# Graph layers on one core: the graph layer's W loaded in halves of its row blocks at four places of the stream, GpSimd's products split with it, and x1's sums in pairs of 64 columns

## Chip, cores, metric

The kernel runs on 1 core of one Trainium2 chip. The time is device microseconds of that core. The inputs are float32, and so are the matmuls, except some of the edge work.

## The reference, cut to what matters

```python
# x: (96, 1024); wq ... wo, W: (1024, 1024); 3168 edges
q, k, v = x @ wq.T + bq, x @ wk.T + bk, x @ wv.T + bv
q2, k2, v2 = (heads(t @ w.T + b) for t, w, b in ((q, wiq, biq), (k, wik, bik), (v, wiv, biv)))
attn = softmax(q2 @ k2.T / 8 + mask)          # 16 heads, mask from the edges and their types
x1 = layernorm(x + (attn @ v2) @ wo.T + bo)
h = x1 @ W
al, ar = h @ a_l, h @ a_r                     # a: (1, 2048), its two halves
e = exp(-leaky_relu(al[src] + ar[dst], 0.1))
h_prime = segment_sum(e[:, None] * h[dst], src) / (segment_sum(e, src)[:, None] + 1e-5)
out = layernorm(x1 + elu(h_prime))
```

## The kernel before, in words

Seven weight matrices (wq, wk, wiq, wik, wv, wiv, wo) stream in as 28 tiles of 256 rows (1 MiB each; tile 4m + t is tile t of matrix m: wq 0 to 3, wk 4 to 7, wiq 8 to 11, wik 12 to 15, wv 16 to 19, wiv 20 to 23, wo 24 to 27). `raw` holds six tiles as they land, `wt` six that are transposed. A tile goes through three hands:

- **Loads.** The SP queue loads the even bands of 32 partitions (two DMAs of 256 KB a tile; four of 128 KB for a tile of wiv), in order, in a program of its own. ScalarE issues the same amount for the odd bands, from its own instruction stream: `LOADS_AT` (L79) says after the evacuation of which tile it issues which loads (L535). Both wait until the tile six before has been transposed (L291). The fourth weight, the graph layer's W (4 MiB), has a place of its own, `gat_w_sb`: `load` (L317) appends a piece g of it to the loads of the tiles in `GAT_W_AFTER` (L68). A piece is a quarter of the columns of all eight row blocks k (L310).
- **VectorE** transposes each tile in two halves (`transpose_tile`, L606), in the order of the tiles. Between them stand other things (L750 to L787): the comparisons of edge keys after tiles 6 to 9, the transposed copies of the vector a (`gat_a_all`, 1.2 us each) after tiles 13 and 14, the mask after tile 15, `read_count` after 17, the masked scores of one bank of heads after each of tiles 17 to 20, the division of the first half of the attention output after tile 25 (`divide_mix`, L716).
- **PE** multiplies. For tiles 0 to 19 `column_products` (L886) keeps the tile as weights: 16 matmuls of 128 columns for an odd tile, 32 of 64 columns for an even one (each shows as two MATMUL records). Tile t waits until ScalarE has evacuated tile t - 2 (L891: `acc_read`). After tile 12 stand the edge matmuls, after tile 16 the scores. Tiles 20 to 23 (`row_products`, L906) and 24 to 27 (`project`, L994) follow, with the attention's transposes and mixes between.

**ScalarE's order** (L527 to L567) is, for each tile: evacuate it, issue the loads of `LOADS_AT`, then place a group of edges (`place_dst`, after tiles 3 to 7, five Square activations and one Relu) and other small work. The softmax's exponentials and the rest follow tile 18.

**W's products with a.** The attention logits of the graph layer need W a_l and W a_r, 16 sums over 1024 columns. GpSimd multiplies 14 of them (`POOL_SIDES`, L430 to L434) into two buffers `wa_prod`, ScalarE sums each (`add_up`, L496); so GpSimd's turn t waits for ScalarE's sum t - 2. VectorE does the last two. GpSimd then adds up the eight row blocks of W's first 384 columns (`wsum`, L435 to L441). The graph layer on PE (L1080 to L1118) waits for all of this and for y; the order there is: y times W, the mean's correction with `wsum`, then `sum_neighbours` (L1062), which multiplies x1 with the attention matrix in chunks of 128 columns, and `summed_products`.

Of the kernel before, what the change touches and what calls it, by code (L numbers as in the profile page):

```python
# [30 lines left out]
def build(nc, x, src, dst, edge_type_5, etw, wq, bq, wk, bk, wv, bv, wiq, biq, wik, bik, wiv, biv, wo, bo,  # L31
# [36 lines left out]
    GAT_W_AFTER = (14, 15, 16, 17)  # L68
# [11 lines left out]
                12: (17,), 13: (18,), 14: (19,), 15: (20,), 16: (21, 22), 17: (23,), 18: (24,)}  # L80
# [7 lines left out]
    with ctx:  # L88
# [221 lines left out]
        def load_gat_w(queue, g, bands):  # L310

            gw = gat_w.rearrange("(a k b) n -> a b k n", a=4, k=KC)
            cols = slice(TR * g, TR * g + TR)
            for a in bands:
                queue.dma_start(w_cols[32 * a:32 * a + 32, :, cols], gw[a, :, :, cols]).then_inc(gat_w_in[g], 16)  # L315
# [24 lines left out]
        def _(pool):  # L340
# [87 lines left out]
            for g in range(4):  # L428
                pool.wait_ge(gat_w_in[g], 64)
            for turn, (k, side) in enumerate(POOL_SIDES):  # L430
                if turn >= 2:
                    pool.wait_ge(wa_ready, turn - 1)
                nc.gpsimd.tensor_tensor(wa_prod[:, turn % 2, :], w_cols[:, k, :], gat_a_all[:, side, :], ALU.mult  # L433
                                        ).then_inc(wa_prod_ready, 1)  # L434
            link(nc.gpsimd.tensor_tensor(wsum[:, :], w_cols[:, 0, 0:3 * P], w_cols[:, 1, 0:3 * P], ALU.add))  # L435
            for k in range(2, KC):
                ins = nc.gpsimd.tensor_tensor(wsum[:, :], wsum[:, :], w_cols[:, k, 0:3 * P], ALU.add)  # L437
                if k < KC - 1:
                    link(ins)
                else:  # L440
                    ins.then_inc(wsum_ready, 1)  # L441
# [6 lines left out]
        def _(act):  # L448
# [78 lines left out]
            for tile in range(T_WIV):  # L527
# [19 lines left out]
                if tile in (16, 17):  # L547
                    add_up((tile - 16,))
                if tile == 18:
                    exps(0)  # L550
                    add_up((2,))
            exps(2)
            load(act, T_WO + 1, ODD_BANDS)
            add_up((3,))
            exps(1)
            add_up((4,))
            exps(3)
            load(act, T_WO + 2, ODD_BANDS)
            add_up((5,))
# [3 lines left out]
            add_up((6, 7, 8))  # L563
            evacuate_probsT((1, 3))
            add_up((9,))
            evacuate_v2(1)
            add_up(range(10, POOL_TURNS))  # L567
# [29 lines left out]
        def _(dve):  # L597
# [106 lines left out]
            def products_with_a(ks):  # L704

                dve.wait_ge(gat_a_spread, 2)
                for g in range(4):
                    dve.wait_ge(gat_w_in[g], 64)
                for i, k in enumerate(ks):
                    if i:  # L710
                        dve.wait_ge(wa_dve_ready, i)
                    nc.vector.scalar_tensor_tensor(
                        out=junk[:, :], in0=w_cols[:, k, :], scalar=1.0, in1=gat_a_all[:, 0, :],
                        op0=ALU.mult, op1=ALU.mult, accum_out=wa[:, k, 0:1]).then_inc(wa_dve_ready, 1)
# [35 lines left out]
            for tile in range(1, TILES):  # L750
# [7 lines left out]
                if tile in (13, 14):  # L758
                    side = tile - 13
                    dve.wait_ge(gat_a_cols_ready, 1)  # L760
                    nc.vector.transpose(gat_a_all[:, side, :].rearrange("p (m r) -> p m r", r=32),
                                        gat_a_cols[:, side * NA // 2:(side + 1) * NA // 2].rearrange(
                                            "p (m r) -> p m r", r=1).to_broadcast([P, NA // 2, 32])
                                        ).then_inc(gat_a_spread, 1)
# [91 lines left out]
        def _(pe):  # L856
# [205 lines left out]
            def sum_neighbours(half):  # L1062

                pe.wait_ge(x1_ready, half + 1)
                for k in range(4):
                    c = (4 * half + k) * P
                    last = nc.tensor.matmul(sums_banks[half][:, k * N:(k + 1) * N], x1_banded[:, c:c + P],
                                            attention[:, :], start=True, stop=True)
# [11 lines left out]
            for g in range(4):  # L1080
                pe.wait_ge(gat_w_in[g], 64)
# [60 lines left out]
```

## Time and profile before

| what | us |
|---|---|
| median of 3 runs | 146.01 |
| lowest, highest | 145.89, 147.04 |
| the profiled execution's own time | 146.3 |
| its span, first to last instruction | 144.5 |
| busy in the span: PE, VectorE, ScalarE, GpSimd | 128.6, 103.5, 53.6, 77.1 |
| moved by DMA | 34.71 MB |

All rows below are of the profiled execution, in microseconds from the start of its span. PE is the matmul engine, PEld its weight loads, DVE VectorE, ACT ScalarE, POOL GpSimd; ACTq is ScalarE's sequencer while it issues a DMA, and "issue" is time in which an engine waited for nothing that the profile shows. "DMA" in a row of waits means the landing of a transfer.

### The profile page before, as it was taken

The numbers are of one execution on the slowest core, as the hardware profiler recorded it, in microseconds if no ns is written. First come the engines' busy times: TensorE is split into PE (matmuls) and PEld (weight loads), VectorE is DVE, ScalarE is ACT, GpSimd is POOL, SyncE is SP. The second block draws the span as 40 slices with busy tenths as digits, with TensorE's granted clock in tenths as the row PEclk, the third lists the DMA queues.
The fourth block names the chain that finished last, engine by engine and source line by source line (L and its number), as shares of the span: only waits on it lengthen the run. The fifth ranks groups of instructions, "written<-read, shape, count | busy, mean of one in ns | idle before, by whom it ended". The sixth has DMA issues, their size and how long they took to land.

```text
span 144.5 us, 3832 instructions
## 1 busy us (share of the span) xinstructions
PE 128.6 (89%) x1558; PEld 115.9 (80%) x1558; DVE 103.5 (72%) x205; ACT 53.6 (37%) x158; POOL 77.1 (53%) x76
## 2 busy tenths in 40 slices
PE   5779949999999699999999787999999999999920
PEld 5768939988899599999999785778789998887810
DVE  0367548799999999479384999987894765745462
ACT  3202120176870810212110469997774300153210
POOL 6998699999101370000009576699999993100010
PEclk9999995999999999999999999999999999999995
DMA  4999999999999999999999999999800000000003
GB/s 113 262 306 312 338 345 347 349 281 346 348 348 350 348 347 350 348 348 347 346 349 348 347 352 346 348 348 346 213 7 5 7 0 0 5 0 0 0 0 109
DMA packets 36178, 34.71 MB, mean 240 GB/s; under 512 B 2984, under 2 KB 35952, under 8 KB 36160
## 3 DMA queue, kind: packets, MB, share of 16 engines
q1 hardware_dynamic: 17920, 17.37, 39.5%
q10 hardware_dynamic: 17696, 16.98, 38.4%
q8 instruction: 12, 0.20, 0.6%
q0 software_dynamic: 544, 0.12, 0.5%
q14 instruction: 6, 0.05, 0.1%
HBM read 34.06 MB, written 0.39 MB: 238 GB/s over the span
## 4 chain that ended last, share of the span: by engine, by line
DMA 28%; PE 25%; issue 14%; DVE 11%; ACTq 10%; ACT 7%; POOLq 0%; POOL 0%; DVEq 0%
DMA raw<-in_L_gnn_wv 9%; DMA raw<-in_L_gnn_wik 9%; PE wide L915 9%; PE misc L1005 8%; DMA raw<-in_L_gnn_wq 8%; DVE wt L623 7%; ACTq L300 5%; ACTq L315 4%; PE acc L901 4%; ACT apart L507 3%; DMA x_nodes<-in_x 3%; PE acc L981 2%; PE acc L1050 1%; ACT late L510 1%; ACT kT L483 1%
## 5 line engine op out<-in xcount | busy, mean ns | idle before, releaser
L623 DVE STREAM_TRANSPOSE wt<-raw 128x1024 f32<-128x1024 f32 x56 | 66.0, 1220 | 17.5 <-DMA raw<-in_L_gnn_wq 6.8
L901 PE MATMUL acc<-xT,wt 128*64 128x96 f32 (+1 forms) x576 | 41.9, 262 | 4.6 <-DVE wt L623 4.6
L901 PEld LDWEIGHTS acc<-xT,wt 128*64 128x64 f32 (+1 forms) x576 | 39.7, 159 | 7.2 <-issue 5.0
L433 POOL TENSOR_TENSOR wa_prod<-gat_w_sb,gat_a_all 128x1024 f32<-128x1024 f32 x14 | 30.4, 2187 | 28.2 <-DMA gat_w_sb<-in_L_gnn_W 22.7
L501 ACT ACTIVATE wa_prod<-wa_prod 128x1024 f32<-128x1024 f32 x14 | 14.8, 1057 | 10.4 <-DVE wt L623 5.5
L915 PE MATMUL wide<-wt,vT 128*96 128x256 f32 x64 | 14.5, 380 | 1.0 <-DVE wt L623 1.0
L901 PE MATMUL acc<-qT,wt 128*64 128x96 f32 (+1 forms) x192 | 13.2, 258 | 1.4 <-ACT q2T L483 1.4
L901 PEld LDWEIGHTS acc<-qT,wt 128*64 128x64 f32 (+1 forms) x192 | 12.6, 155 | 1.9 <-ACT q2T L483 1.6
L915 PEld LDWEIGHTS wide<-wt,vT 128*96 128x96 f32 x64 | 10.1, 163 | 4.1 <-issue 1.1
L901 PE MATMUL acc<-kT,wt 128*64 128x96 f32 (+1 forms) x192 | 13.1, 257 | 0.0
L901 PEld LDWEIGHTS acc<-kT,wt 128*64 128x64 f32 (+1 forms) x192 | 12.7, 155 | 0.2
L445 POOL TENSOR_TENSOR small<-small 96x1 f32<-96x1 f32 x2 | 1.1, 566 | 19.1 <-DVE small L692 19.1
L1005 PE MATMUL misc<-qT,wt 128*64 128x96 f32 x256 | 11.3, 248 | 0.0
L1005 PEld LDWEIGHTS misc<-qT,wt 128*64 128x64 f32 x256 | 10.7, 137 | 0.6 <-issue 0.4
L507 ACT ACTIVATE apart<-node_ids,edge_cols 128x96 f32<-128x96 f32 x25 | 7.2, 364 | 8.7 <-issue 7.1
L437 POOL TENSOR_TENSOR wsum<-wsum,gat_w_sb 128x384 f32<-128x384 f32 x6 | 7.3, 1220 | 0.5
L634 DVE SCALAR_TENSOR_TENSOR scratch<-misc,edge_cols,later 128x128 f32<-128x128 f32 x25 | 7.0, 343 | 0.0
L483 ACT ACTIVATE qT<-acc,biasT 128x96 f32<-128x96 f32 x8 | 2.3, 337 | 11.3 <-PE acc L901 11.3
L417 POOL TENSOR_SCALAR probs<-probs 128x2400 bf16<-128x2400 bf16 x1 | 6.3, 6300 | 0.1
L423 POOL TENSOR_TENSOR late<-late,edge_work 128x2400 bf16<-128x2400 bf16 x1 | 4.2, 4212 | 3.4 <-ACT late L510 3.4
L492 ACT ACTIVATE probs<-probs,small 96x96 f32<-96x96 f32 x16 | 5.8, 373 | 0.5 <-DVE small L681 0.5
L1050 PE MATMUL acc<-gat_w_sb,vT 128*96 128x256 f32 (+1 forms) x32 | 5.9, 330 | 0.0
(170 smaller groups left out, 158.9 us busy)
## 6 DMA issues: line engine op xcount, KB each, us to landing
raw<-in_L_gnn_wk SPq DMA_DIRECT2D x8, 256.0 KB, 12.7
raw<-in_L_gnn_wk ACTq DMA_DIRECT2D x8, 256.0 KB, 12.0
raw<-in_L_gnn_wiq SPq DMA_DIRECT2D x8, 256.0 KB, 12.3
raw<-in_L_gnn_wiq ACTq DMA_DIRECT2D x8, 256.0 KB, 10.8
raw<-in_L_gnn_wik SPq DMA_DIRECT2D x8, 256.0 KB, 11.0
raw<-in_L_gnn_wik ACTq DMA_DIRECT2D x8, 256.0 KB, 11.4
gat_w_sb<-in_L_gnn_W SPq DMA_DIRECT2D x8, 256.0 KB, 11.8
gat_w_sb<-in_L_gnn_W ACTq DMA_DIRECT2D x8, 256.0 KB, 12.7
```

The lines of the kernel that those rows point to most:

```text
L300: queue.dma_start(to, rows[:, :, 256 * a:256 * a + 256]).then_inc(raw_in[slot], 16)
L417: nc.gpsimd.tensor_scalar(src_hot, src_hot, 0.0, None, ALU.is_equal).then_inc(src_hot_ready, 1)
L433: nc.gpsimd.tensor_tensor(wa_prod[:, turn % 2, :], w_cols[:, k, :], gat_a_all[:, side, :], ALU.mult).then_inc(wa_prod_ready, 1)
L437: ins = nc.gpsimd.tensor_tensor(wsum[:, :], wsum[:, :], w_cols[:, k, 0:3 * P], ALU.add)
L501: nc.scalar.activation(wa_prod[:, turn % 2, :], wa_prod[:, turn % 2, :], ACT.Copy, accum_out=wa[:, k, side:side + 1]).then_inc(wa_ready, 1)
L507: last = nc.scalar.activation(apart[:, j, :], node_ids[:, :], ACT.Square, scale=-1.0, bias=edge_cols[:, 1, DG * g + j:DG * g + j + 1])
L623: nc.vector.transpose(o, i).then_inc(wt_ready, 1)
L634: last = nc.vector.scalar_tensor_tensor(out=junk[0:EP, at + j * EP:at + (j + 1) * EP], in0=misc[g % 4][0:EP, j * EP:(j + 1) * EP], scalar= ...
L901: last = nc.tensor.matmul(acc[turn % 2][c:c + cols, j * N:(j + 1) * N], wt[:, slot, at:at + cols], rhs[:, k, :], start=(k == 0), stop=(k = ...
L915: last = nc.tensor.matmul(wide[t // 2][0:N, (t % 2) * TR:(t % 2 + 1) * TR], vT[:, k, :], wt[:, slot, k * TR:(k + 1) * TR], start=(i == 0), ...
L1005: last = nc.tensor.matmul(misc[2 + t // 2][c:c + PROJECT_COLS, i * N:(i + 1) * N], wt[:, tile % NWT, at:at + PROJECT_COLS], oT[:, k, :], s ...
L1050: last = nc.tensor.matmul(acc[part][0:N, 0:cols.stop - cols.start], yT[:, k, :], gat_w_sb[:, k, cols], start=(k == 0), stop=(k == KC - 1))
```

## The change

Three edits. W's pieces become: piece g holds row blocks k 0 to 3 (g 0 and 1) or 4 to 7 (g 2 and 3), and in them two quarters of the columns, so that a queue issues four DMAs of 128 KB for a piece instead of two of 256 KB; the pieces go behind tiles 12, 13, 21 and 22 instead of 14 to 17. GpSimd waits for the first two pieces only, does its eight products of row blocks 0 to 3 and three of the adds of `wsum`, then waits for the others. ScalarE's loads of tiles 17 to 22 and its sums move to earlier tiles with it, VectorE's copies of a from after tiles 13, 14 to after 10, 11. Third, `sum_neighbours` multiplies chunks of 64 columns, two into one bank.

```diff
-    GAT_W_AFTER = (14, 15, 16, 17)
+    GAT_W_AFTER = (12, 13, 21, 22)

     LOADS_AT = {0: (5,), 1: (6,), 2: (7,), 3: (8, 9), 4: (10, 11), 5: (12,), 6: (13,), 7: (14,), 9: (15,), 10: (16,),
-                12: (17,), 13: (18,), 14: (19,), 15: (20,), 16: (21, 22), 17: (23,), 18: (24,)}
+                11: (17,), 12: (18,), 13: (19,), 14: (20,), 15: (21,), 16: (22,), 17: (23,), 18: (24,)}
...
         def load_gat_w(queue, g, bands):
 
             gw = gat_w.rearrange("(a k b) n -> a b k n", a=4, k=KC)
-            cols = slice(TR * g, TR * g + TR)
-            for a in bands:
-                queue.dma_start(w_cols[32 * a:32 * a + 32, :, cols], gw[a, :, :, cols]).then_inc(gat_w_in[g], 16)
+            ks = slice(KC // 2 * (g // 2), KC // 2 * (g // 2) + KC // 2)
+            for q in range(2 * (g % 2), 2 * (g % 2) + 2):
+                cols = slice(TR * q, TR * q + TR)
+                for a in bands:
+                    queue.dma_start(w_cols[32 * a:32 * a + 32, ks, cols], gw[a, :, ks, cols]
+                                    ).then_inc(gat_w_in[g], 16)
...
             pool.wait_ge(gat_a_spread, 2)
-            for g in range(4):
-                pool.wait_ge(gat_w_in[g], 64)
-            for turn, (k, side) in enumerate(POOL_SIDES):
...
+            def products(turns):
...
+            for g in range(2):
+                pool.wait_ge(gat_w_in[g], 128)
+            products(range(0, KC))
             link(nc.gpsimd.tensor_tensor(wsum[:, :], w_cols[:, 0, 0:3 * P], w_cols[:, 1, 0:3 * P], ALU.add))
-            for k in range(2, KC):
+            for k in range(2, KC // 2):
+                link(nc.gpsimd.tensor_tensor(wsum[:, :], wsum[:, :], w_cols[:, k, 0:3 * P], ALU.add))
+            for g in range(2, 4):
+                pool.wait_ge(gat_w_in[g], 128)
+            products(range(KC, POOL_TURNS))
+            for k in range(KC // 2, KC):
...
-                if tile in (16, 17):
-                    add_up((tile - 16,))
+                if 13 <= tile < 18:
+                    add_up((tile - 13,))
                 if tile == 18:
                     exps(0)
-                    add_up((2,))
+                    add_up((5,))
             exps(2)
             load(act, T_WO + 1, ODD_BANDS)
-            add_up((3,))
+            add_up((6,))
             exps(1)
-            add_up((4,))
+            add_up((7,))
             exps(3)
             load(act, T_WO + 2, ODD_BANDS)
-            add_up((5,))
             evacuate_probsT((0, 2))
             evacuate_v2(0)
             load(act, T_WO + 3, ODD_BANDS)
-            add_up((6, 7, 8))
+            add_up((8, 9))
             evacuate_probsT((1, 3))
-            add_up((9,))
+            add_up((10,))
             evacuate_v2(1)
-            add_up(range(10, POOL_TURNS))
+            add_up(range(11, POOL_TURNS))
...
-                if tile in (13, 14):
-                    side = tile - 13
+                if tile in (10, 11):
+                    side = tile - 10
...
                 for k in range(4):
                     c = (4 * half + k) * P
-                    last = nc.tensor.matmul(sums_banks[half][:, k * N:(k + 1) * N], x1_banded[:, c:c + P],
-                                            attention[:, :], start=True, stop=True)
+                    for u in range(0, P, PROJECT_COLS):
+                        last = nc.tensor.matmul(sums_banks[half][u:u + PROJECT_COLS, k * N:(k + 1) * N],
+                                                x1_banded[:, c + u:c + u + PROJECT_COLS],
+                                                attention[:, :], start=True, stop=True)
```

The waits on `gat_w_in` on VectorE and PE go from 64 to 128, as each piece now is eight DMAs over both queues.

## Rows read from the trace of the kernel before

**Rows 1.** The page's 40 slices: DMA busy in tenths, and GB/s.
```profile
DMA  4999999999999999999999999999800000000003
GB/s 113 262 306 312 338 345 347 349 281 346 348 348 350 348 347 350 348 348 347 346 349 348 347 352 346 348 348 346 213 7 5 7 0 0 5 0 0 0 0 109
```
**Rows 2.** Windows: us, busy us of PE, PEld, DVE, ACT, POOL, granted clock, DMA.
```profile
56.00:80.00 24.00, 23.59 (x350) 22.69 (x349) 15.36 (x30) 3.66 (x14) 3.94 (x2) 1.00 1.10 347
...
89.00:103.00 14.00, 14.00 (x83) 11.05 (x82) 12.42 (x14) 12.20 (x40) 12.47 (x7) 1.00 1.10 337
```
**Rows 3.** Timeline of PE: start, us, instructions, idle before and what ended it.
```profile
41.68 6.60 PE L901 MATMUL acc<-qT,wt 128*64 128x96 f32 x96
49.70 6.60 PE L901 MATMUL acc<-qT,wt 128*64 128x96 f32 x96 [1.42 <-ACT q2T L483]
...
75.78 3.81 PE L901 MATMUL acc<-xT,wt 128*128 128x96 f32 x32
80.31 2.86 PE L901 MATMUL acc<-xT,wt 128*64 128x96 f32 x64 [0.73 <-DVE wt L623]
83.81 3.78 PE L901 MATMUL acc<-xT,wt 128*128 128x96 f32 x32 [0.63 <-DVE wt L623]
88.54 7.12 PE L915 MATMUL wide<-wt,vT 128*96 128x256 f32 x32 [0.95 <-DVE wt L623]
```
**Rows 4.** The chain that ended last: start, us, what.
```profile
21.51 5.42 PE acc L901 x32
...
112.76 6.15 PE misc L1005 x144
```
**Rows 5.** Timeline of DVE: tiles 18, 19 and 25, and the division.
```profile
78.92 2.37 DVE L623 STREAM_TRANSPOSE wt<-raw 128x1024 f32<-128x1024 f32 x2 [2.05 <-DMA raw<-in_L_gnn_wv]
...
82.43 2.36 DVE L623 STREAM_TRANSPOSE wt<-raw 128x1024 f32<-128x1024 f32 x2
...
100.28 2.37 DVE L623 STREAM_TRANSPOSE wt<-raw 128x1024 f32<-128x1024 f32 x2 [0.94 <-DVE small L748]
...
102.77 0.75 DVE L723 TENSOR_TENSOR late<-acc,small 96x256 f32<-96x256 f32 x2
```
**Rows 6.** Windows for line L296 (the wiv loads): us, none busy, granted clock, DMA share, GB/s.
```profile
70.00:86.00 16.00, 1.00 1.10 348
```
**Rows 7.** Timeline of ACT and its sequencer, from tile 13's load to tile 8's evacuation.
```profile
39.38 1.22 ACTq L300 DMA_DIRECT2D raw<-in_L_gnn_wik  x1
40.65 1.44 ACT L507 ACTIVATE apart<-node_ids,edge_cols 128x96 f32<-128x96 f32 x5 [1.06 <-issue]
...
42.76 0.34 ACT L483 ACTIVATE kT<-acc,biasT 128x96 f32<-128x96 f32 x1
...
43.12 0.47 ACTq L300 DMA_DIRECT2D raw<-in_L_gnn_wik  x1
43.62 3.30 ACTq L315 DMA_DIRECT2D gat_w_sb<-in_L_gnn_W  x2
46.97 1.44 ACT L507 ACTIVATE apart<-node_ids,edge_cols 128x96 f32<-128x96 f32 x5 [3.63 <-issue]
...
49.07 0.34 ACT L483 ACTIVATE q2T<-acc,biasT 128x96 f32<-128x96 f32 x1
```
**Rows 8.** Windows around tile 3, columns as in rows 2.
```profile
18.30:21.50 3.20, 1.23 (x21) 0.94 (x18) 1.38 (x2) 0.94 (x4) 3.12 (x2) 1.00 1.10 345
...
22.00:25.00 3.00, 3.00 (x16) 3.00 (x16) 2.34 (x3) 0.00 (x0) 2.75 (x4) 0.50 1.10 347
```
**Rows 9.** Timeline of POOL: the first products and the weight sums.
```profile
76.06 3.96 POOL L433 TENSOR_TENSOR wa_prod<-gat_w_sb,gat_a_all 128x1024 f32<-128x1024 f32 x2 [22.67 <-DMA gat_w_sb<-in_L_gnn_W]
...
112.84 7.71 POOL L437 TENSOR_TENSOR wsum<-wsum,gat_w_sb 128x384 f32<-128x384 f32 x6
```
**Rows 10.** Timeline of PE: x1's sums.
```profile
126.86 2.00 PE L1067 MATMUL misc<-attention,scratch 96*128 96x96 f32 x16
```
**Rows 11.** The page's DMA issues: W on ScalarE's queue, KB each, us to landing.
```profile
gat_w_sb<-in_L_gnn_W ACTq DMA_DIRECT2D x8, 256.0 KB, 12.7
```

More of the change, by code:

```diff
@@ L427, in _ @@
             pool.wait_ge(gat_a_spread, 2)
-            for g in range(4):
-                pool.wait_ge(gat_w_in[g], 64)
-            for turn, (k, side) in enumerate(POOL_SIDES):
[L431 to L434, printed above, removed]
-            link(nc.gpsimd.tensor_tensor(wsum[:, :], w_cols[:, 0, 0:3 * P], w_cols[:, 1, 0:3 * P], ALU.add))
-            for k in range(2, KC):
+            def products(turns):
+                for turn in turns:
+                    k, side = POOL_SIDES[turn]
+                    if turn >= 2:
+                        pool.wait_ge(wa_ready, turn - 1)
+                    nc.gpsimd.tensor_tensor(wa_prod[:, turn % 2, :], w_cols[:, k, :], gat_a_all[:, side, :], ALU.mult
+                                            ).then_inc(wa_prod_ready, 1)
+            for g in range(2):
+                pool.wait_ge(gat_w_in[g], 128)
+            products(range(0, KC))
+            link(nc.gpsimd.tensor_tensor(wsum[:, :], w_cols[:, 0, 0:3 * P], w_cols[:, 1, 0:3 * P], ALU.add))
+            for k in range(2, KC // 2):
[4 more added lines that the diff above has]
+            for k in range(KC // 2, KC):
                 ins = nc.gpsimd.tensor_tensor(wsum[:, :], wsum[:, :], w_cols[:, k, 0:3 * P], ALU.add)
@@ L707, in products_with_a @@
                 for g in range(4):
-                    dve.wait_ge(gat_w_in[g], 64)
+                    dve.wait_ge(gat_w_in[g], 128)
                 for i, k in enumerate(ks):
@@ L1080, in _ @@
             for g in range(4):
-                pe.wait_ge(gat_w_in[g], 64)
+                pe.wait_ge(gat_w_in[g], 128)
             pe.wait_ge(yT_ready, 4)
```

## Prediction, made before the changed kernel ran

> **What bounds the kernel now.** I read the busy slices first, then the chain of waits, the timelines of PE, ScalarE and VectorE, and the stretches by window. Three things are to be seen. The DMA engines are full at about 348 GB/s from the fourth slice to about 103 us [rows 1]: one MiB (a tile, or one piece of W) takes 1.049 MB / 348 GB/s = 3.0 us. PE has no idle time either from 49.70 us to the end of tile 17 at 79.59, then waits 0.73, 0.63 and 0.95 us for VectorE's transposes of tiles 18, 19 and 20, and from 88.54 to 103 is busy again in 14.00 of 14.00 us [rows 2, 3]. From there its work runs on to the end of the projection: 112.76 + 6.15 = 118.91 [rows 4]. After 118.91 the graph layer is a chain of its own, which asks only when y is done. So whatever delays PE between 49.70 and 118.91 reaches the end, less what the three waits give back (0.73 + 0.63 + 0.95 = 2.31 us); and what makes PE earlier helps only until the next stream wait. That wait is tile 25: VectorE sat idle and began it at 100.28, when its DMA had landed (the instruction named as releaser, L748, had long ended), and only behind it in VectorE's order comes the division of the first half of the attention output, at 102.77 [rows 5]. PE's next step needs that result, and PE itself arrives there at 103.5. Stream and PE are level at that point.
>
> **Order of the loads.** No byte is added, so tiles 23 to 27 land when they do now. Tile 18 has two pieces of W ahead of it instead of four and lands 6 us sooner, about 72.9 instead of 78.92 [rows 5]; tiles 19 and 20 too; tiles 13 to 15 land 3, 6 and 3 us later. The late ones cost nothing: tile 13 would be transposed about 57, and PE, without a pause from 49.70, comes to it only after tiles 10 and 11 (6.60), tile 12 (2.9) and the edges, past 59. The early ones could remove the 2.31 us.
>
> The pieces of W now go as four DMAs of 128 KB for each queue, not two of 256 KB. The wiv tiles already load by 128 KB, and their stretch runs at 348 GB/s [rows 6], like the others [rows 1]: cost taken 0. The bounds are 0 and the issue time of the extra DMAs, 8 per queue by at most 0.47 us (an unblocked 256 KB issue [rows 7]) = 3.8 us, which falls in ScalarE's idle time or in an issue that is blocked anyway. A rule against this edit stands in the Trainium skill, DMA: Bandwidth & Descriptors, Bandwidth: DMAs should be batched to 1 MiB or more. By it W should come slower; this trace, at 348 GB/s for pieces of 128 KB, disagrees while many are in flight, and the sum gives it nothing.
>
> **Where ScalarE issues W (the term that decides).** ScalarE issues half of every load from its own instruction stream. Today's rows [rows 7] show what a full queue does. After the evacuation of tile 6 it issues tile 13 (0.32 us, then 1.22, ending 40.60: already held). It then places an edge group (40.65 to 42.73), evacuates tile 7 at 42.76 and issues tile 14 quickly (0.32 and 0.47). Now the first piece of W takes 3.30 us for two DMAs, to 46.92, and all behind it waits: edge group 4 starts at 46.97 (3.63 us idle, "issue") and the evacuation of tile 8 comes at 49.07. PE's tile 10 needs that evacuation and starts at 49.70, after 1.42 us idle [rows 3].
>
> The change puts the first piece behind tile 12, thus behind the evacuation of tile 5 (35.85), and the second behind tile 13, after that of tile 6. The bytes ahead in ScalarE's queue are the same at each place in the stream: W's piece 0 takes tile 13's place, tile 13 that of tile 14, W's piece 1 that of piece 0. So:
> - piece 0 is accepted at 40.60, as tile 13 is today;
> - edge group 2 then runs 40.65 to 42.73, the evacuation of tile 6 comes at 42.76 (today just ahead of tile 13's issues, about 39.0), and tile 13 is issued until 43.6;
> - piece 1 is held until 46.92; edge group 3 takes 2.08 us; the evacuation of tile 7 runs 49.07 to 49.64 (today 42.76 to 43.3).
>
> PE's tile 8 needs the evacuation of tile 6: it starts at 43.35 instead of 41.68 and ends about 46.2. Tile 9 needs that of tile 7: it starts at 49.70, exactly where tile 10 starts today. One odd tile, 3.81 us (tile 17 has the same shape [rows 3]), is thereby pushed behind the point from which PE has no slack: **+3.8 us**. The bounds: 0, if the halves are accepted at once, as the 0.47 us row would have it, and +4.3, if the halves hold the queue 0.25 us longer at each of the two places. I take 3.8, since the rows of the full queue are in the very same place of the stream. The evacuation of tile 8 moves to about 52.1, which tile 10 (from about 53.5) no longer feels.
>
> **The clock.** PE would stand still from 46.2 to 49.70. The granted clock shows what a shorter pause did: in 18.3 to 21.5 PE was busy 1.23 of 3.20 us, and from 22 to 25 it ran at 0.50, the 1.2 GHz level [rows 8]; tile 3 took 5.42 us [rows 4] instead of 3.81. The pause of 1.42 us before tile 10 left the clock at 1.00. The new one of 3.5 us, 1.7 us of idle shortly ahead of it, is nearer to the first. It costs up to 5.42 - 3.81 = 1.6 us; bounds 0 and 1.7; taken **+1.4**, as the low stretch may begin inside the pause. The Trainium skill, TensorE: Matmul & The Clock Gate, HAM oscillation, names such waits as what returns the engine to half rate; that trace row agrees.
>
> **What is given back.** From tile 10 on PE is 3.8 + 1.4 = 5.2 us late: tile 17, which starts as the scores end, runs from 75.78 + 5.2 = 81.0 [rows 3] to 84.8. VectorE has tile 18 on hand and is paced by the scores: its masks can start when the first banks of scores are done, about 80.3, then follows a tile each 3.51 us (82.43 - 78.92 [rows 5]): tile 18 from 81.5, tile 20 from 88.5 and ready at 90.9. PE comes to tile 20 at 84.8 + 2.86 + 3.78 = 91.4. So all three waits vanish: **-2.3**, by a margin of 0.5 us; the bound on the other side is 0. PE then starts tile 20 at 91.4 instead of 88.54 (+2.9), meets tiles 22 to 27 ready (tile 25 is transposed at 102.7, its need is past 104) and ends the projection about 121.8.
>
> **ScalarE's sums and GpSimd's products.** Eight products start when piece 1 has landed, about 57.7 instead of 76.06 [rows 9]. ScalarE's sums (1.25 us each) stand behind the evacuations of tiles 13 to 17, where a tile of PE takes 2.9 to 3.8 us: hidden. Six products follow after tile 22's piece, and the weight sums end about 116: nothing gained, since today they end at 112.84 + 7.71 = 120.55, right in time for the graph layer, which needs them some 4 us after its start at 118.91. ScalarE may be held again at piece 3, behind tile 22, until about 82; the evacuation of tile 17 comes only at 84.8. The moved VectorE copies of a (2 by 1.2 us) go from tiles 13, 14 to 10, 11, and delay tile 12 to about 54, when PE is past tile 11 at 49.70 + 6.60 = 56.3 at the earliest. Cost 0; without this cover, 2.4 us.
>
> **x1's sums.** 8 matmuls with 128 columns take 2.00 us [rows 10]. 16 with 64 columns, at the projection's 6.15 us / 72 = 85 ns [rows 4], take 1.4 us. The aggregation's matmuls, ScalarE's elu and the end follow directly: **-0.55**. Bounds 0 (the sums wait for x1's second half or for ScalarE's copies) and -0.65.
>
> **Sum.** +3.8 + 1.4 - 2.3 - 0.55 = +2.35 us. Against the profiled execution's 146.3 that is 148.65; the span would be 146.9. The median of the runs is 146.01, 0.3 below it, and 146.01 + 2.35 = **148.4**.
>
> **Rivals.**
> (a) The clock stays up. All else as above: 146.01 + 0.95 = 147.0. For it: a pause of 1.42 us did nothing. Against it: 1.98 us did.
> (b) The other side, not slower: ScalarE's queue takes W's halves without holding it. It decides if the evacuation of tile 7 ends before about 45.9. For it: the 0.47 us issues. Against it: the held ones. Then PE loses no time, and even reaches tile 20 about 85.3, since tile 18 is early; but at the division behind tile 25 (102.77) all of that is lost again, as tile 25 lands no sooner. What remains is the -0.55 of the tail: 145.5. This is also why I give "faster by over 1%" next to nothing.
> (c) Worse: with ScalarE 5 us late, its loads (each waits for an evacuation six tiles back) come so late that the stream runs dry, or VectorE misses its 0.5 us margin and the waits stay. Today 12.7 us lie between ScalarE's issue of a piece of W and its landing [rows 11]; for tiles 19 to 21 some 5 us less would be left. Tile 25 landing 2 us later than today would start to cost: about 150.2.
> (d) The change does not do what it says: ScalarE gets W's second half no earlier into its order and GpSimd's eight products wait for their sums (two buffers) as today. GpSimd is not what the end waits for, so this alone leaves (b)'s 145.5.
>
> **Chances.** Forecast 0.63; (a) 0.17; (b) with (d) 0.11; (c) 0.09. The forecast's own range is 147.6 to 149.3. The range 146.5 to 149.6 holds forecast and (a), leaves out (b) and most of (c). 1% of 146.01 is 1.46 us, about what a measurement of this kernel tells from no change: slower from 147.5 on takes the forecast, (c) and little of (a), 0.71; the same takes (a) and (b), 0.25; faster 0.04.
>
> **What would show it.** Right: ScalarE's issues of W held to about 40.6 and 46.9, PE idle before an even tile near 41.7 (1.6 us) and before an odd one near 46.2 (3.5 us), a granted clock of 0.5 after it; no waits at tiles 18 to 20; tile 20's products about 91.4; the row sums of x1 in about 1.4 us. Wrong: the evacuation of tile 7 near 44; or tile 20's products before 89; or a wait of VectorE for DMA at tiles 19 to 22, which would be (c).

## The result and the profile after

The changed kernel takes 149.78 us, median of 4 runs (148.50 to 150.79), beside 145.95 us (145.67 to 147.04) for the kernel before on the same chip: a ratio of 1.0219, 95% interval 1.0113 to 1.0325. Slower, as forecast, and by more than the 148.4 said: the median lies just above the range of 146.5 to 149.6, while the ratio applied to 146.01 gives 149.2, inside it. A ratio counts only the runs within 1.5% of the fastest of their kernel; where a kernel's times spread, as several do here, the ratio shows less than the medians. The profiled run took 149.11 us, its span 147.4, against 146.3 and 144.5 before.

ScalarE's timeline of the changed kernel (start, length, engine, line, operation, idle time before it and its releaser), the part that answers to [rows 7]:

```profile
37.73 2.37 ACTq L317 DMA_DIRECT2D gat_w_sb<-in_L_gnn_W  x4
40.14 1.44 ACT L520 ACTIVATE apart<-node_ids,edge_cols 128x96 f32<-128x96 f32 x5 [3.61 <-issue]
42.25 0.34 ACT L496 ACTIVATE kT<-acc,biasT 128x96 f32<-128x96 f32 x1
43.10 3.22 ACTq L317 DMA_DIRECT2D gat_w_sb<-in_L_gnn_W  x4
46.37 1.44 ACT L520 ACTIVATE apart<-node_ids,edge_cols 128x96 f32<-128x96 f32 x5 [3.55 <-issue]
48.48 0.34 ACT L496 ACTIVATE kT<-acc,biasT 128x96 f32<-128x96 f32 x1
```

The two holds are there: pieces 0 and 1 of W stop ScalarE until 40.10 and 46.32, and the evacuations of tiles 6 and 7 (42.25, 48.48) wait behind them. PE's timeline, for [rows 3, 4]:

```profile
42.92 4.21 PE L913 MATMUL acc<-qT,wt 128*64 128x96 f32 x64 [2.19 <-ACT kT L496]
49.10 10.34 PE L913 MATMUL acc<-qT,wt 128*128 128x96 f32 x128 [1.97 <-ACT kT L496]
78.92 10.34 PE L913 MATMUL acc<-xT,wt 128*128 128x96 f32 x128
89.28 7.12 PE L927 MATMUL wide<-wt,vT 128*96 128x256 f32 x32
103.44 0.82 PE L1029 MATMUL misc<-ident,probs 96*96 96x96 f32 x8
106.62 0.55 PE L1001 MATMUL misc<-ident,late 96*128 96x96 f32 x4 [2.36 <-DVE late L735]
```

Tiles 8 and 9 wait for those evacuations, so tile 17 starts at 78.92, 3.14 us later than at 75.78. Then there is no pause before tiles 18, 19 and 20, and tile 20 starts at 89.28 where it started at 88.54: only 0.74 us of the loss is left. Had nothing else happened, the kernel would have ended about 146.7, less what the shorter sums give. But a new wait of 2.36 us stands before line 1001, for VectorE's division. VectorE's timeline, for [rows 5]:

```profile
96.89 2.37 DVE L623 STREAM_TRANSPOSE wt<-raw 128x1024 f32<-128x1024 f32 x2 [0.60 <-DMA raw<-in_L_gnn_wo]
```

This is tile 24 in the kernel before. The changed kernel's tiles 23, 24 and 25 and its division:

```profile
96.77 2.37 DVE L635 STREAM_TRANSPOSE wt<-raw 128x1024 f32<-128x1024 f32 x2 [2.00 <-DMA raw<-in_L_gnn_wiv]
99.81 2.37 DVE L635 STREAM_TRANSPOSE wt<-raw 128x1024 f32<-128x1024 f32 x2 [0.67 <-DMA raw<-in_L_gnn_wo]
103.33 2.37 DVE L635 STREAM_TRANSPOSE wt<-raw 128x1024 f32<-128x1024 f32 x2 [1.07 <-issue]
105.82 0.75 DVE L735 TENSOR_TENSOR late<-acc,small 96x256 f32<-96x256 f32 x2
```

Tile 25 is transposed at 103.33 instead of 100.28, and the division behind it comes at 105.82 instead of 102.77: 3.05 us, which is also what the end of the projection lost (121.96 against 118.91). The chain of waits has a transfer of wo ahead of tile 25 (start, length, what):

```profile
90.56 11.62 DMA raw<-in_L_gnn_wo
```

By this row the transfer ends at 102.18, but that is also the moment at which VectorE is done with tile 24 (99.81 + 2.37), and the chain of the run with the halves alone, further down, ends its transfer in the same way at the end of tile 24, at 97.54. There tile 25 starts 2.23 us later:

```profile
99.77 2.37 DVE L636 STREAM_TRANSPOSE wt<-raw 128x1024 f32<-128x1024 f32 x2 [2.15 <-issue]
```

So 102.18 is no landing that can be relied on. The idle time ahead of tile 25 (1.07 us, and 0.94 in the kernel before) varies from kernel to kernel, as a wait for the rest of its data would. I read 103.33 as the landing, as the prediction read 100.28. Tile 24, whose start the rows put down to its DMA in both kernels, is late by nearly as much: 99.81 against 96.89, 2.92 us. Why the stream is late shows in the windows (start:end, length, busy time of each engine, granted clock, DMA share, GB/s), of the changed kernel:

```profile
44.00:46.20 2.20, 2.20 (x36) 2.20 (x33) 2.20 (x6) 0.00 (x0) 0.29 (x1) 0.55 1.10 342
62.00:76.00 14.00, 14.00 (x195) 13.58 (x193) 10.72 (x22) 4.99 (x14) 4.39 (x2) 1.00 1.11 319
76.00:100.00 24.00, 23.99 (x251) 20.95 (x248) 18.78 (x33) 16.20 (x56) 15.17 (x10) 1.00 1.10 346
```

Before, 62 to 76 us moved 348 GB/s. The queues' share of it, from the start to 76 us: first the kernel before, then the changed one (q1 is SyncE's queue, q10 ScalarE's; packets, MB, share of the 16 engines):

```profile
q1 hardware_dynamic: 12830, 12.42, 54.1%
q10 hardware_dynamic: 12441, 12.05, 51.8%
```

```profile
q1 hardware_dynamic: 12945, 12.43, 55.8%
q10 hardware_dynamic: 12132, 11.69, 50.3%
```

SyncE's queue has moved as much as before, ScalarE's 0.36 MB less. At half of 348 GB/s that is 2.1 us, and a tile is complete only with both halves. Where it lost them is plain in the changed kernel from 72 to 73 us, the same columns:

```profile
q1 hardware_dynamic: 220, 0.21, 109.9%
q10 hardware_dynamic: 6, 0.01, 3.3%
```

ScalarE's queue is all but empty there, and SyncE's alone moves 0.21 MB in 1 us, where both together move 0.35. The DMA share stays at 1.10 and over: the busy digits look full while the bytes fall. ScalarE's loads of tiles 18 and 19 went out at 62.29 and 68.13, behind the evacuations of tiles 12 and 13, which were 2.93 and 3.14 us later than before (62.28 and 68.12 against 59.35 and 64.98). Of the 3.05 us the missing bytes account for 2.1; what the other 0.95 is stays open.

### The profile page after: what moved, and what is told of

Same layout as the page of the kernel before. It is cut to its first block, busy times and chain, and to the rows that moved or that the text cites. A ratio compares the mean times of both kernels' runs of the same rounds, so it can differ in the third digit from the quotient of the medians.

```text
span 147.4 us, 3881 instructions
## 1 busy us (share of the span) xinstructions
PE 129.2 (88%) x1574; PEld 116.0 (79%) x1574; DVE 103.0 (70%) x205; ACT 53.8 (36%) x158; POOL 75.3 (51%) x76
## 4 chain that ended last, share of the span: by engine, by line
PE 32%; DMA 22%; issue 14%; ACTq 14%; ACT 9%; DVE 5%; POOLq 0%; POOL 0%; DVEq 0%
PE acc L913 18%; DMA raw<-in_L_gnn_wk 9%; DMA raw<-in_L_gnn_wo 8%; PE misc L1017 8%; ACTq L317 7%; DMA raw<-in_L_gnn_wq 5%; ACTq L296 3%; ACT apart L520 3%; DVE wt L635 3%; ACTq L300 2%; ACTq L307 2%; PE wide L966 1%; ACT wa_prod L514 1%; PE acc L1062 1%; ACT late L523 1%
## 5 line engine op out<-in xcount | busy, mean ns | idle before, releaser
L913 PE MATMUL acc<-xT,wt 128*64 128x96 f32 (+1 forms) x576 | 40.5, 258 | 3.4 <-DVE wt L635 3.2
L913 PEld LDWEIGHTS acc<-xT,wt 128*64 128x64 f32 (+1 forms) x576 | 38.1, 155 | 6.2 <-DVE wt L635 3.1
L913 PE MATMUL acc<-qT,wt 128*64 128x96 f32 (+1 forms) x192 | 14.6, 279 | 4.2 <-ACT kT L496 4.2
L913 PEld LDWEIGHTS acc<-qT,wt 128*64 128x64 f32 (+1 forms) x192 | 13.9, 170 | 4.8 <-ACT kT L496 4.6
L913 PEld LDWEIGHTS acc<-kT,wt 128*64 128x64 f32 (+1 forms) x192 | 12.7, 155 | 0.2
L688 DVE SCALAR_TENSOR_TENSOR probs<-misc,mask 96x96 f32<-96x96 f32 x16 | 2.9, 235 | 4.8 <-PE misc L981 4.8
## 6 DMA issues: line engine op xcount, KB each, us to landing
raw<-in_L_gnn_wk SPq DMA_DIRECT2D x8, 256.0 KB, 12.7
```

The lines of the kernel that those rows point to most:

```text
L913: last = nc.tensor.matmul(acc[turn % 2][c:c + cols, j * N:(j + 1) * N], wt[:, slot, at:at + cols], rhs[:, k, :], start=(k == 0), stop=(k = ...
```

## The experiments

Theory 1 (the prediction's): the hold of ScalarE in front of tiles 8 and 9 costs, less what the vanished waits give back. Theory 2 (its rival c): ScalarE's late loads make the stream late, and tile 25 ends last.

**One part at a time.** First the kernel before with x1's sums alone in pairs of 64 columns.

```
-  matmul(sums[half][:, k*N:(k+1)*N], x1_banded[:, c:c + P], ...)
+  for u in range(0, P, 64):
+      matmul(sums[half][u:u + 64, k*N:(k+1)*N], x1_banded[:, c + u:c + u + 64], ...)
```

> The kernel before with x1's sums in pairs of 64 columns and nothing else. In the changed kernel the sums took 1.47 us from start to the next matmul (131.44 - 129.97) against 1.84 us (128.70 - 126.86) before, so both theories below expect -0.2 to -0.4 us: 145.6 to 145.8 us beside 146.0. My forecast had -0.55.

145.75 us against 146.10, ratio 0.9986 (0.9962 to 1.0011): not to be told from nothing, and a gain of at most 0.55 us.

Then the halves, the DMAs of 128 KB and GpSimd's split, with W at its old places, and ScalarE's and VectorE's orders and x1's sums as before.

```
-    GAT_W_AFTER = (12, 13, 21, 22)
+    GAT_W_AFTER = (14, 15, 16, 17)
```

> The kernel before with W by halves of its row blocks in DMAs of 128 KB, at the old places (behind tiles 14 to 17), and GpSimd's products split in 8 and 6 with it; ScalarE's and VectorE's orders and x1's sums as before. Theories 1 and 2: the size of the DMAs and the split cost nothing: 145.7 to 146.3. Rival 3 (the smaller DMAs or the split are what costs: they hold ScalarE's queue longer or slow the stream): 147 or more.

146.20 us, ratio 1.0010 (0.9985 to 1.0034). Smaller DMAs and halves cost nothing that these runs can tell: what costs is where the pieces stand, and what was moved with them.

Then the reverse: the kernel before, whole pieces, only the first two moved.

```
-    GAT_W_AFTER = (14, 15, 16, 17)
+    GAT_W_AFTER = (12, 13, 16, 17)
```

> The kernel before with W's pieces behind tiles 12, 13, 16 and 17: only the first two pieces are moved; they keep 256 KB DMAs, and so does everything else. From tile 16 on the stream has the old order. Theory 1: ScalarE is held to about 40.1 and 46.4 as in the changed kernel and tile 9 waits until about 49; PE is 3 us late or more at tile 10, and the time is 146.8 to 149. If only the second half's place mattered (theory 2): 146.0, no change.

147.72 us (147.16 to 149.90), ratio 1.0120 (1.0074 to 1.0167). PE's timeline and a window of its profiled run (148.93 us):

```profile
42.01 2.86 PE L901 MATMUL acc<-qT,wt 128*64 128x96 f32 x64 [1.47 <-ACT kT L483]
48.30 13.30 PE L901 MATMUL acc<-qT,wt 128*128 128x96 f32 x128 [3.43 <-ACT kT L483]
```

```profile
50.00:54.00 4.00, 4.00 (x21) 4.00 (x20) 2.76 (x4) 1.18 (x3) 3.23 (x1) 0.50 1.10 345
```

Here is the forecast pause of 3.4 us, and after it a granted clock of 0.50, the 1.2 GHz level: tiles 9 to 11 take 13.30 us instead of 10.34. PE reaches tile 20 at 91.44 (forecast for the change: 91.4), tile 25 is transposed at 102.25, and from 48.30 us to the end of the projection the chain runs on PE alone. Theory 1 is confirmed as one way in which this move loses. The second way is there too, beside it: from 58 to 60 us ScalarE's queue moved 0.04 and 0.02 MB in a microsecond, and the window from 58 to 62 us shows 255 GB/s. Theory 1 isn't the whole: the changed kernel is slower still, and its profiled run lost otherwise.

**Other places and other orders.** W's first half behind tiles 14, 15:

```
-    GAT_W_AFTER = (12, 13, 21, 22)
+    GAT_W_AFTER = (14, 15, 21, 22)
```

> The changed kernel, but W's first two pieces go behind tiles 14 and 15 instead of 12 and 13; pieces 2 and 3 stay behind 21 and 22. Theory 1: ScalarE is held only where it was held before, PE's tile 10 starts at 49.7 as before, the loads of tiles 18 to 20 are issued 3 us earlier than in the changed kernel and the queue does not run dry; tile 25 is transposed from about 100.3, and the time is that of the kernel before less the sums' gain: 145.5 to 146. Theory 2: there are even fewer pieces of W between tiles 15 and 21, so the dip of the stream stays and tile 25 comes at 102 or later: 147.5 or more.

146.57 us (145.53 to 152.00), ratio 1.0033 (0.9995 to 1.0071). Most of the loss goes, as far as that can be said: the changed kernel was not run on this chip (chip 2, as for the next run). And one run, the profiled one, took 152.00: there one piece held ScalarE for 4.55 us, PE stood 2.70 us, the clock fell and the stream dropped to 250 GB/s from 72 to 76 us.

The changed kernel with ScalarE's loads of tiles 18 to 21 one evacuation earlier:

```
-  11: (17,), 12: (18,), 13: (19,), 14: (20,), 15: (21,), 16: (22,)
+  11: (17, 18), 12: (19,), 13: (20,), 14: (21,), 16: (22,)
```

> The changed kernel, but ScalarE issues tiles 18, 19, 20 and 21 one evacuation earlier (18 after 11, 19 after 12, 20 after 13, 21 with W's piece 2 after 14). Theory 1 (ScalarE, held by W's pieces 0 and 1, is late; its own queue then runs dry, and tile 25 lands 3 us late): the stream keeps 340 GB/s or more between 68 and 76 us, tile 25's transpose starts at 101.3 or earlier instead of 103.3, and the time falls by 1.5 to 2.4 us against the changed kernel, to about 147. Rival, theory 2 (the order of the stream itself is to blame: between tiles 14 and 21 no W fills it, and a tile's load waits for the slot of the tile six before): the slots are no freer, so the dip and the 103.3 stay and the time is that of the changed kernel, 148.5 to 149.8.

148.97 us (145.60 to 152.04), ratio 1.0058 (1.0012 to 1.0104). PE and a window of its profiled run (149.37):

```profile
48.87 13.31 PE L913 MATMUL acc<-qT,wt 128*128 128x96 f32 x127 [3.28 <-ACT kT L496]
92.12 7.12 PE L927 MATMUL wide<-wt,vT 128*96 128x256 f32 x32
```

```profile
72.00:76.00 4.00, 4.00 (x63) 3.88 (x60) 4.00 (x4) 1.61 (x4) 1.61 (x1) 1.00 1.11 347
```

The dip at 72 us is gone (one to 223 GB/s stands at 58 to 62 us instead), and the time is about that of the result: this run lost on PE, with the clock at the low level behind the pause. Its best runs, 145.60 and 146.10, suggest that without that the earlier loads make up for nearly all; no profile of one of them was kept, so this is not shown. In the profiled runs the two ways stand beside each other, and each run pays for the one that is longer.

**Taking out the clock.** The changed kernel with 6 and 7 matmuls of no use in the two pauses:

```
+  for _ in range({8: 6, 9: 7}.get(tile, 0)):
+      matmul(wide[1][:, 0:P], ident, ident)
```

> The changed kernel with matmuls of no use in PE's two pauses: 6 ahead of tile 8's wait, 7 ahead of tile 9's, of 0.27 us each, into a bank that is not in use. They fill 1.6 and 1.9 us of the pauses, which stay. If the fall of the clock after the pauses adds to the cost (up to 6.8 us at 0.50 in a look at a kernel with the same pauses), the granted clock stays at 1.00 from 41 to 60, and the slow end of the runs (149.5 to 151) goes: median 148.3 or less against 149 to 149.8. If the clock adds nothing: no difference.

151.08 us (149.01 to 154.38), ratio 1.0271 (1.0197 to 1.0346). I had expected 148.3 or less, but the measure for it is the changed kernel run beside it on the same chip, which took 155.89 (155.74 to 156.81; it follows below): the matmuls of no use take 4.8 us off, and the slowest run with them is faster than the fastest without. On this chip, then, the fall of the clock and what follows from it is the larger part of the loss. In the profiled run (149.50 us) the clock was 1.00 through the pauses; a window and VectorE's tile 25:

```profile
72.00:76.00 4.00, 4.00 (x61) 3.91 (x61) 0.98 (x3) 1.72 (x4) 2.63 (x2) 1.00 1.13 270
```

```profile
103.72 2.37 DVE L635 STREAM_TRANSPOSE wt<-raw 128x1024 f32<-128x1024 f32 x2 [1.13 <-issue]
```

With no fall of the clock there, the stream dips all the same, tile 25 is as late as in the result, and so is the end. The hold is still there (tile 9 starts at 48.90) and makes ScalarE late; theory 2 carries this part without the clock.

**Taking out the hold, first try.** SyncE issues all of pieces 0 and 1:

```
+  if g >= 2: load_gat_w(queue, g, bands)
+  elif bands is EVEN_BANDS: load_gat_w(queue, g, EVEN_BANDS + ODD_BANDS)
```

> The changed kernel, but SP issues all of W's pieces 0 and 1 (both its own and ScalarE's bands); pieces 2 and 3 stay shared. The order of the stream is unchanged, only ScalarE is no longer held behind the evacuations of tiles 5 and 6. Theory 1 (that hold is the first cause of everything): no hold of over 1.5 us there, PE starts tiles 8, 9 and 10 at about 41, 44 and 48 with under 1 us idle and no fall of its clock, the stream does not dip at 68 to 76 us, tile 25 is transposed at 100 to 101, and the time is 145.2 to 146.2. Rival, theory 2 (the order of the stream is to blame): the dip and 103.3 stay, 147.5 or more.

160.46 us (158.68 to 162.52), ratio 1.0929 (1.0873 to 1.0986), where I had expected 145.2 to 146.2. No hold: tile 9 starts at 44.01. But:

```profile
43.00:58.00 15.00, 14.05 (x206) 13.60 (x205) 11.34 (x13) 4.22 (x14) 4.74 (x3) 1.00 1.12 284
58.00:65.00 7.00, 5.18 (x49) 4.84 (x47) 2.37 (x2) 0.92 (x4) 0.00 (x0) 1.00 1.13 241
```

```profile
71.07 2.37 DVE L639 STREAM_TRANSPOSE wt<-raw 128x1024 f32<-128x1024 f32 x2 [9.42 <-DMA raw<-in_L_gnn_wik]
```

These are its windows and VectorE's tile 14. PE then stands 8.01 us before tile 14's products, and the clock goes to 0.63 in the window from 72 to 80 us. It is tempting to call this theory 2's mechanism, but the queues' shares say otherwise. From 58 to 65 us, and then from 76 to 84:

```profile
q10 hardware_dynamic: 898, 0.86, 58.6%
q1 hardware_dynamic: 899, 0.82, 54.8%
```

```profile
q1 hardware_dynamic: 1672, 1.59, 113.8%
```

In the first stretch both queues moved the same amount, and together they reached only 241 GB/s: an empty queue is not the cause there, and what is stays open. In the second ScalarE's queue moved nothing, and SyncE's alone reached 198 GB/s. So this run shows the rate of one queue alone, but not what theory 2 costs: a slow stream for a reason unknown, the pause and the clock are all in its 14 us.

**The changed kernel again**, beside the last two variants and the one that moves two pieces only, on chip 3.

> The changed kernel once more, on the chip of the other three, as their measure: 148.5 to 150.8 by its first runs. Both theories expect the same.

155.89 us (155.74 to 156.81), ratio 1.0683 (1.0651 to 1.0715). The same kernel as in the result, 6 us slower, while the kernel before stood at 146.08 (145.55 to 146.50) in the same runs. PE, and the queues to 76 us:

```profile
49.47 12.72 PE L913 MATMUL acc<-qT,wt 128*128 128x96 f32 x122 [3.25 <-ACT kT L496]
111.62 0.90 PE L1001 MATMUL misc<-ident,late 96*128 96x96 f32 x4 [3.94 <-DVE late L735]
```

```profile
q1 hardware_dynamic: 13072, 12.54, 57.3%
q10 hardware_dynamic: 11689, 11.25, 48.9%
```

Both ways in one run. As I read the rows, one feeds the other: the pause of 3.25 us drops the clock, ScalarE's evacuations come later by it, its queue is now 0.80 MB behind the kernel before, tile 25 is transposed at 108.33, PE stands 3.94 us for the division, and from 111 to 117 us the clock is at 0.50 a second time. Where the clock fell in the profiled runs: in the first one already in tile 8, behind 2.19 us of idle, so that tile 8 took 4.21 us instead of 2.86, the pause before tile 9 was only 1.97 us, and tiles 9 to 11 ran at 1.00. Here tile 8 ran at full speed behind 2.08 us, the pause before tile 9 was 3.25, and the clock fell behind that. With the loads one evacuation earlier it was 2.21 and 3.28 us, and it fell as here. So the length of the first pause alone doesn't decide it, and no row says what does. The 4.8 us that the fillers took off say that the fall matters for the time. Why all five runs here are 5 to 8 us slower than the first four isn't settled.

**Taking out the hold, second try.** ScalarE's own issues spread, each piece of W behind an evacuation of its own:

```
+ ACT_LOADS = {..., 3: (8, 9), 4: (10,), 5: (11,), 6: (12,), 7: ("W0",), 8: (13,), 9: ("W1",), 10: (14,),
+   11: (15, 16), 12: (17,), 13: (18, 19), 14: (20,), 15: (21,), 16: ("W2",), 17: (22, "W3"), 18: (23,), 19: (24,)}
... (ScalarE's loop now issues by this table)
```

> The changed kernel with ScalarE's issues in the same order of the stream but spread so that each comes when its queue has room and before the queue is empty: tile 12 after the evacuation of 6, W's piece 0 after 7, 13 after 8, piece 1 after 9, 14 after 10, 15 and 16 after 11, 17 after 12, 18 and 19 after 13, 20 after 14, 21 after 15, piece 2 after 16, 22 and piece 3 after 17, 23 after 18, 24 after 19. Theory 1, in its present form (ScalarE's part does it, in two ways: held by a full queue it makes PE late, and late it leaves its queue empty, which the other queue cannot make good): PE starts tiles 8, 9 and 10 near 40, 44 and 48, the stream keeps 340 GB/s from 44 to 100 us, tile 25 is transposed at 99.5 to 101, and the time is 145.0 to 146.2. If the order of the stream is to blame: 147.5 or more.

157.11 us (155.78 to 158.66), ratio 1.0725 (1.0681 to 1.0768). Up to 66 us nearly all went as expected: tiles 8 and 9 start at 39.98 and 43.93, the clock stays at 1.00, and the stream is full but for 302 GB/s from 50 to 54 us. Then VectorE and GpSimd:

```profile
66.41 2.38 DVE L671 CAST mask_part<-latest_i 96x96 f32<-96x96 int32 x1
69.49 2.35 DVE L676 TENSOR_SCALAR weight_term<-mask_part,etw_soft 96x96 f32<-96x96 f32 x1
73.22 4.61 DVE L642 STREAM_TRANSPOSE wt<-raw 128x1024 f32<-128x1024 f32 x4
```

```profile
66.37 2.36 POOL L441 TENSOR_TENSOR wa_prod<-gat_w_sb,gat_a_all 128x1024 f32<-128x1024 f32 x1 [4.68 <-ACT wa_prod L518]
69.43 2.34 POOL L441 TENSOR_TENSOR wa_prod<-gat_w_sb,gat_a_all 128x1024 f32<-128x1024 f32 x1 [0.70 <-ACT wa_prod L518]
```

A cast of 96x96 takes 2.38 us where it takes 0.20 in the changed kernel, and ends with GpSimd's product; so does a tensor_scalar (0.27 otherwise). Tile 16's transposes come some 4 us late, PE stands 4.63 us before them, the clock falls, ScalarE's queue is empty from 82 to 84 us, and the rest follows as above. The Trainium skill, SBUF — State Buffer, "SBUF: two separate sides", has a rule for this: a GpSimd operation and a VectorE operation that is in a two-port mode or has two inputs in SBUF need the same pair of ports, and the one that starts first holds the pair for its whole instruction while the other waits. The trace agrees for the operations shown, each of which ends with the product, though no row says in which mode they ran; the transposes beside a product keep their 1.2 us.

Two variants of it, run beside it and so with the same collision. The division behind tile 24:

```
   if tile == 24:
       invert_rowsums(0)
+      divide_mix(0); evacuate_oT(0)
```

> As the kernel with spread issues, and VectorE divides the first half of the attention output (with its oT) after the transpose of tile 24 instead of 25. My reading is that this division stands behind tile 25's landing and eats whatever is gained ahead of it. Then, with tile 20's products from about 86: the division near 99 to 100 instead of 103, and 142.5 to 144.5 in all. If PE or the stream's last tiles bound the end all the same: 145 to 146.

154.20 us (150.22 to 157.22); the times spread too far for a ratio. In its profiled run three operations of the mask took 2.31, 2.41 and 2.08 us, tile 16 was transposed at 75.23, and PE stood 6.50 us before it. And ScalarE's loads of tiles 19 to 21 later:

```
-  13: (18, 19), 14: (20,), 15: (21,), 16: ("W2",)
+  13: (18,), 15: (19, 20), 16: (21, "W2")
```

> As the kernel with spread issues, but ScalarE issues tiles 18 to 21 late, about when the changed kernel does: 18 after the evacuation of tile 13, 19 and 20 after 15, 21 and piece 2 after 16. PE is held nowhere. Theory 1: the stream falls to 240 to 300 GB/s near 68 to 76 us, tile 25 lands 1.5 to 3 us later than in the kernel with spread issues, and the time is 147 to 149: the second way alone. If an empty queue of ScalarE costs nothing while SP's is full: as the kernel with spread issues.

157.28 us, ratio 1.0741 (1.0698 to 1.0784), no more than the 157.11 beside it. The stream dipped earlier (269 and 204 GB/s by slices) as theory 2 says, but the time was set by the late mask: this doesn't show what late loads alone cost.

**The collision out as well.** The variant with the early division, and GpSimd's third product after the mask ("the last but one run" in the expectation is that variant):

```
+  if turn == 2: pool.wait_ge(mask_ready, 1)
-  if 13 <= tile < 18: add_up((tile - 13,))
+  if tile in (13, 14): add_up((tile - 13,))
+  if tile in (16, 17): add_up((tile - 14,))
-  exps(0); add_up((5,))
+  exps(0); add_up((4, 5))
```

> The kernel of the last but one run (ScalarE's issues spread, so that none is held; the division behind tile 24) with one edit: GpSimd begins its third product of w_a only when VectorE has finished the mask, and ScalarE adds that product up behind tile 16 instead of tile 15. Theory: the spread kernels lost because GpSimd's product lay over VectorE's small operations on the mask (2.31 us for one of 0.15, 2.41 us for one of 0.27, 2.08 us for one of 0.26), which put tile 16's transposes at 75.2 us, let PE idle 6.5 us and dropped the granted clock. Then the mask's operations are all under 0.35 us here, tile 16 is transposed from about 69 to 70 us, PE has no idle over 3 us before tile 17, the stream stays near 347 GB/s to 80 us, tile 25 is transposed by 100.5 us, and the median is 142.5 to 145.5 us. Rival: the loss has another source, and the mask's operations were late beside it: they are short, and tile 25 is late all the same, with 149 to 157 us. Half way: mask short, 145.5 to 148.5 us, if ScalarE's wait for the third product moves its loads of tiles 21 and 22.

144.69 us (144.45 to 145.03, 6 runs) against 146.28, ratio 0.9900 (0.9872 to 0.9928): the fastest version of all, with hardly any spread, though by 1.0% only. These runs were on chip 1. VectorE, GpSimd and two windows of its profiled run:

```profile
66.42 0.21 DVE L675 CAST mask_part<-latest_i 96x96 f32<-96x96 int32 x1
68.98 4.61 DVE L646 STREAM_TRANSPOSE wt<-raw 128x1024 f32<-128x1024 f32 x4
102.76 2.36 DVE L646 STREAM_TRANSPOSE wt<-raw 128x1024 f32<-128x1024 f32 x2
```

```profile
69.57 4.71 POOL L443 TENSOR_TENSOR wa_prod<-gat_w_sb,gat_a_all 128x1024 f32<-128x1024 f32 x2 [8.00 <-ACT wa_prod L520]
```

```profile
70.00:76.00 6.00, 5.64 (x108) 5.46 (x108) 5.69 (x12) 1.14 (x4) 4.29 (x2) 1.00 1.10 348
80.00:84.00 4.00, 4.00 (x57) 3.88 (x53) 3.96 (x9) 0.77 (x1) 0.00 (x0) 1.00 1.10 339
```

The mask takes its 0.15 to 0.27 us a step, tile 16 starts at 68.98, PE waits 0.37 us for it, the clock stays at 1.00 and the stream at 348 and 339. One mark missed: tile 25 is transposed at 102.76, not by 100.5, since VectorE takes the division's follow-up (L752) ahead of it. PE isn't held up by that, having the division since 99.97. Beside the variant without the wait, the median is 9.5 us lower (154.20 to 144.69), but the two ran on different chips, and one kernel alone, the changed one, differed by 6 us between two sets of runs, so this is no measure of the wait. What the rows show for it is tile 16 6.25 us earlier (75.23 to 68.98) and 6.1 us less idle on PE. The order of the stream is that of the changed kernel, with W's pieces behind tiles 12, 13, 21 and 22, so the order itself is not what made that one slow. How much belongs to the early division was not run apart: PE's wait in the changed kernel was for the division behind tile 25, and with it moved ahead, the stream's last tiles have more room.

## Why the prediction was half right

- **ScalarE is held by the full queue: right.** Evacuations of tiles 6 and 7 forecast at 42.76 and 49.07, measured 42.25 and 48.48; PE 3.14 us late at tile 17, where 3.8 was taken.
- **The clock, +1.4: mis-sized, both ways.** It isn't a term of one size. In the profiled run it fell in tile 8 (0.55 in 44.0 to 46.2), not behind the pause before tile 9 as forecast, and slowed only a tile whose successor waited anyway: about 0. In other runs of this kernel and of its variants it fell behind the pause and cost 13.30 - 10.34 = 3.0 us. I took a middle that no run showed, and left out what a fall does to ScalarE behind it: on chip 3 the fillers, which keep the clock up, took 4.8 us off. The Trainium skill, TensorE: Matmul & The Clock Gate, "HAM oscillation", tells of a kernel whose TensorE starts at the low clock again after each wait for a DMA. The trace agrees in part, as the waits here are for ScalarE and VectorE: 3.25 us of idle before tile 9 on chip 3 were followed by the fall, and 3.94 us before the division by a second one.
- **The three waits vanish, -2.3: right.** Measured 3.14 - 0.74 = 2.40.
- **x1's sums, -0.55: too large.** From their first to the next matmul 131.44 - 129.97 = 1.47 us, against 128.70 - 126.86 = 1.84 before: 0.37.
- **128 KB DMAs at 0, halves, GpSimd and ScalarE's sums hidden: right here** (ratio 1.0010), but GpSimd's cover was luck. In the profiled run of the halves alone two operations of the mask already took 1.13 and 1.98 us beside its products, and nothing waited for them; in the changed kernel the third product started at 70.43, when the mask was done. As soon as ScalarE wasn't late any more, the third product ran beside the mask, and there it cost.
- **"No byte is added, so tiles 23 to 27 land when they do now": this is the step that failed.** The bytes were the same, but ScalarE issues half of them, and its lateness emptied its queue: 0.36 MB less at 76 us, tile 25 at 103.33. The move of two places alone has tile 25 at 102.25, 2 us late, though nothing waited for it there. The prediction had the mechanism as rival (c), priced 150.2, with a chance of 0.09, which was far too low: its own sum had ScalarE 5 us late and 12.7 us [rows 11] of queue to live on, and I never added up ScalarE's issue times against its landings tile by tile. With 3 us of lateness the queue was already empty at 72 us.

The sum of the profiled run is thus 3.05 (tile 25) - 0.37 (sums), and 2.81 was measured. The forecast +2.35 is near it, but by another road: on PE's alone it would have been 0.74 - 0.37. That the time came out where it did in these four runs is partly luck: in the run that moves two pieces only, where the clock falls behind the pause, PE's road alone gives +2.9 (148.93), and the same changed kernel was 9.8 us slower than the kernel before on chip 3.

## What to carry to other kernels

An engine that issues half of a stream must not be late itself: check each of its issues against the landing that it feeds, and give a load that fills the queue a place where nobody waits behind it. "No byte is added" fixes the end of a stream only while both queues have work. Before an engine is given work beside another's, look at what that other does then: products of 2 us beside a chain of ten small operations made the next tile 6 us late.

## What the runs showed of the hardware

- One queue alone doesn't fill the DMA engines: 198 GB/s where ScalarE's queue was empty for 8 us, and 0.21 MB in 1 us in the changed kernel's dip, against 348 GB/s with both, while the DMA share rises from 1.10 to 1.14. The busy share hides it; the GB/s and the queues' own shares show it.
- Low GB/s don't prove an empty queue: with SyncE issuing all of W's first half, both queues had work and moved 241 GB/s together.
- A product on GpSimd stretched VectorE's cast, tensor_scalar, scalar_tensor_tensor and tensor_tensor in SBUF to its own end (0.15 to 0.27 us became 1.13 to 2.41), and left the transposes alone.
- The changed kernel, whose PE stands idle for 2 to 3 us twice, has no single time: 148.50 to 150.79 in one set of runs, 155.74 to 156.81 in another, where the kernel before kept to 145.45 to 147.08 in all.
